# Attention weights transposed by head and multiplied with V in 32-column quarters, in a gated cross-attention and quantised feed-forward layer

**Profile.** The page is one execution under the profiler, slowest core; times in us unless marked ns, Lnnn a source line. Parts: engine busy times, 40 slices in busy tenths (PEclk is TensorE's granted clock), DMA queues, the critical chain, the costliest instruction groups (busy, mean ns, idle before and its releaser), DMA issues. The chain is left out here.

```text
span 1376.4 us, 20603 instructions
## 1 busy us (share of the span) xinstructions
PE 1313.2 (95%) x6566; PEld 847.0 (62%) x6614; DVE 1069.0 (78%) x1647; ACT 670.9 (49%) x910; POOL 343.8 (25%) x124
## 2 busy tenths in 40 slices
PE   6989999999999999999999997899999999799887
PEld 4677777778778778777777775344444444344333
DVE  5879779879878878977987975688888888755454
ACT  3444663564464465465456444444444444554452
POOL 4032233123123133223313321000000000067666
PEclk9999999999999999999999999899999999999999
DMA  7553223223134233322322302355445544399995
GB/s 232 200 185 102 68 98 102 66 98 119 49 100 131 60 102 103 95 79 98 109 71 98 109 20 96 136 201 209 185 189 198 198 176 172 134 359 361 357 365 218
DMA packets 47748, 208.17 MB, mean 151 GB/s; under 512 B 11126, under 2 KB 11638, under 8 KB 35447
## 3 DMA queue, kind: packets, MB, share of 16 engines
q1 hardware_dynamic: 47719, 207.79, 42.7%
HBM read 120.59 MB, written 84.61 MB: 149 GB/s over the span
## 5 line engine op out<-in xcount | busy, mean ns | idle before, releaser
L429 POOL TENSOR_TENSOR Pr<-Pr,ri 128x1232 f32<-128x1232 f32 x64 | 144.2, 2254 | 591.4 <-DVE ri L1056 591.4
L673 PE MATMUL work<-xqT,W_T 128*128 128x512 bf16 x998 | 233.0, 383 | 3.5 <-ACT xqT L878 1.6
L673 PEld LDWEIGHTS work<-xqT,W_T 128*128 128x128 bf16 x1024 | 97.7, 98 | 127.7 <-DVE hs L1245 12.6
L587 PE MATMUL work<-PT,Vbd 103*128 103x512 f32 (+1 forms) x384 | 175.9, 594 | 0.0
L707 PE MATMUL work<-Wd_T,hq 128*128 128x512 bf16 x689 | 157.5, 388 | 15.5 <-DVE hq L1295 14.4
L885 ACT ACTIVATE sil<-work,wsc 128x512 f32<-128x512 f32 x128 | 88.0, 688 | 122.3 <-PE work L673 120.4
L773 ACT ACTIVATE Pr<-Pr 128x1232 f32<-128x1232 f32 x64 | 78.9, 1232 | 115.1 <-DVE Pr L1043 115.1
L707 PEld LDWEIGHTS work<-Wd_T,hq 128*128 128x128 bf16 x704 | 69.2, 100 | 104.2 <-issue 23.4
L1033 DVE TENSOR_REDUCE mx<-score 128x8 f32<-128x616 f32 x128 | 100.4, 793 | 40.6 <-PE score L576 40.0
L452 POOL TENSOR_TENSOR y<-y,x 128x1024 f32<-128x1024 f32 x32 | 111.7, 3492 | 66.1 <-DVE y L1301 66.1
L1245 DVE SCALAR_TENSOR_TENSOR hs<-work,wsc,sil 128x512 f32<-128x512 f32 x128 | 94.5, 747 | 42.5 <-ACT sil L885 40.6
(11 more groups left out here) (137 smaller groups left out, 2486.8 us busy)
## 6 DMA issues: line engine op xcount, KB each, us to landing
hl<-h_dram SPq DMA_DIRECT2D x30, 1408.0 KB, 8.9
h_dram<-hs SPq DMA_DIRECT2D x60, 512.0 KB, 3.3
Kbd<-kimg_dram SPq DMA_DIRECT2D x15, 1232.0 KB, 6.8
xs<-in_x SPq DMA_DIRECT2D x16, 1024.0 KB, 4.8
x_dram<-xs SPq DMA_DIRECT2D x16, 1024.0 KB, 8.6
x<-x_dram SPq DMA_DIRECT2D x16, 1024.0 KB, 5.2
out_x<-y SPq DMA_DIRECT2D x32, 512.0 KB, 5.3
h_dram<-hs SPq DMA_DIRECT2D x30, 384.0 KB, 2.9
```

The lines of the kernel that those rows point to most:

```text
L429: nc.gpsimd.tensor_tensor(pr, pr, ri[:, j % 2, :].unsqueeze(2).to_broadcast([P, H, KEYS]), ALU.mult).then_inc(p_made, 1)
L587: last = nc.tensor.matmul(work[:, g, :], Vbd[:w, 3 * g + r, :], PT[:w, 3 * g + r, :], start=(r == 0), stop=(r == 2))
L673: last = nc.tensor.matmul(psum, W_T[:, k, kb, it * P:(it + 1) * P], xqT[:, half, kb, :], start=(kb == 0), stop=(kb == DB - 1))
```

**Starting point.**

| What | Value |
|---|---|
| median of 3 runs | 1378.05 us (1377.46 to 1380.34) |
| profiled execution, span | 1376.4 us |
| PE (TensorE matmul) busy | 1313.2 us, 95% |
| PEld (TensorE weight load) busy | 847.0 us, 62% |
| DVE (VectorE) busy | 1069.0 us, 78% |
| ACT (ScalarE) busy | 670.9 us, 49% |
| POOL (GpSimd) busy | 343.8 us, 25% |
| mean granted TensorE clock | 0.986 of full speed |

**Reference program.**

```python
# x (4, 2048, 512), ctx (4, 77, 512), 16 heads of 32, all float32; H, DK = 16, 32
query = split_heads(layernorm(x) @ wq.T + bq)
key_h = split_heads(ctx @ wk.T + bk)
value = split_heads(ctx @ wv.T + bv)
scores = einsum('bhqd,bhkd->bhqk', query, key_h) / sqrt(DK)
attn = softmax(where(mask == 0, -1e9, scores))
a = merge_heads(einsum('bhqk,bhkd->bhqd', attn, value)) @ wo.T + bo
x = x + tanh(g_xattn) * a
# then x + tanh(g_ffn) * FFN(layernorm(x)): activations and weights rounded to 8 bits,
# gate and up to 1408 columns, silu(gate) * up, rounded again, and down to 512
```

**Patch.** P is transposed head by head, 16 times 77 columns in place of 12 times 103 or 102, with four 128-token blocks each. ScalarE copies two heads (two banks) at a time, so there are 8 copies of 77 x 1024 in place of 12 of 103 x 512, and the four banks make two pairs in place of four single buffers. V stays as it was computed, keys by features, without an image; each head's V (77 x 32) is multiplied alone, and its 32 output rows go to their own quarter of the partitions, so a group of four heads is four matmuls without accumulation in place of three that accumulate. The building of the image and its small DMAs go, and two SBUF tiles get other places (the weight buffer `wbf` and `PT`).

```diff
+        Vb [KEYS, D] f32 in place of Vbd [VP, NT, P];  PT [KEYS, H, TOK] in place of [ROWS, NT, TOK]
+        wbf, _ = place(w_end, ("wbf", [P, I], bf16))          # over raw
...
             def load_v(c):
-                sp.dma_start(Vbd[:].rearrange("p t d -> p (t d)"),
-                             at_index(vimg_dram, 1, batch_of(c))).then_inc(v_loaded, 16)
+                sp.dma_start(Vb[:], at_index(v_dram, 1, batch_of(c))).then_inc(v_loaded, 16)
...
-            for j, r, k0, k1, p0, p1 in pieces():
-                for b in range(B):
-                    sp.dma_start(v_tiles[p0:p1, b, :, r, j * DK:(j + 1) * DK],
-                                 v_heads[k0:k1, b, :, j, :]).then_inc(vpiece, 16)
+            sp.dma_start(Vb[:], v_sb[:, 0, :]).then_inc(v_loaded, 16)
+            sp.dma_start(v_dram, v_sb[:]).then_inc(v_out, 16)
...
                 if load_raw:
-                    sp.wait_ge(w_bytes, 2 * c)
+                    sp.wait_ge(w_mm, c)
                     load_raw()
...
             def transpose_p(c, a, b, after_queries=True):
                 for n in range(a, b):
-                    if n >= 4:
-                        pe.wait_ge(pt_ev, NT * c + n - 3)
+                    if n >= 2:
+                        pe.wait_ge(pt_ev, HP * c + n - 1)
                     elif after_queries:
-                        pe.wait_ge(q_lo, 4 * c + 5 + n)
+                        pe.wait_ge(q_lo, 4 * c + 6 + 2 * n)
...
-                    lo, w = CUTS[n % 3]
-                    lo += (n // 3) * GK
-                    for j in range(4):
-                        last = nc.tensor.transpose(work[:w, n % 4, j * P:(j + 1) * P], Pr[:, j, lo:lo + w],
-                                                   ident[:])
+                    for h in (2 * n, 2 * n + 1):
+                        for j in range(4):
+                            last = nc.tensor.transpose(work[:KEYS, h % 4, j * P:(j + 1) * P],
+                                                       Pr[:, j, h * KEYS:(h + 1) * KEYS], ident[:])
                     last.then_inc(pt_mm, 1)
...
             def values(c, g, weight_blocks=None):
-                pe.wait_ge(pt_ev, NT * c + 9 + g)
+                pe.wait_ge(pt_ev, HP * c + 7 + g // 2)
...
-                for r, (lo, w) in enumerate(CUTS):
-                    last = nc.tensor.matmul(work[:, g, :], Vbd[:w, 3 * g + r, :], PT[:w, 3 * g + r, :],
-                                            start=(r == 0), stop=(r == 2))
+                for j in range(HG):
+                    h = HG * g + j
+                    last = nc.tensor.matmul(work[j * DK:(j + 1) * DK, g, :], Vb[:, h * DK:(h + 1) * DK],
+                                            PT[:, h, :], start=True, stop=True)
                 last.then_inc(o_mm, 1)
...
-                transpose_p(c - 1, 0, 4)
+                transpose_p(c - 1, 0, 3)
                 scores(c, 0)
-                transpose_p(c - 1, 4, 8)
+                transpose_p(c - 1, 3, 6)
                 scores(c, 1)
-                transpose_p(c - 1, 8, NT)
+                transpose_p(c - 1, 6, HP)
...
             def p_out(c, a, b):
                 for n in range(a, b):
-                    act.wait_ge(pt_mm, NT * c + n + 1)
-                    w = CUTS[n % 3][1]
-                    nc_a.activation(PT[:w, n, :], work[:w, n % 4, :], ACT.Copy).then_inc(pt_ev, 1)
+                    act.wait_ge(pt_mm, HP * c + n + 1)
+                    two = 2 * (n % 2)
+                    nc_a.activation(PT[:, 2 * n:2 * n + 2, :], work[:KEYS, two:two + 2, :],
+                                    ACT.Copy).then_inc(pt_ev, 1)
...
-                p_out(c - 1, 0, 4)
+                p_out(c - 1, 0, 2)
                 weight_bytes(c - 1, 2 if count == 2 * D else 1, count)
-                p_out(c - 1, 4, NT)
+                p_out(c - 1, 2, HP)
```

More of the change, by code:

```diff
@@ L42 @@
 HK = H * KEYS
[L43 to L46, removed]
+HP = H // 2
 EPS = 1e-5
@@ L112, in build @@
         W_T, Wd_T, w_end = place(w_at, ("W_T", [P, 2, DB, I], bf16), ("Wd_T", [P, IB, D], bf16))
-        (raw, wi8, wbf, WqT_hi, WqT_lo, WoT_hi, WoT_lo, Kbd, Vbd, at) = place(
+        (raw, wi8, WqT_hi, WqT_lo, WoT_hi, WoT_lo, Kbd, Vb, at) = place(
             w_end,
-            ("raw", [P, I], f32), ("wi8", [P, I], i8), ("wbf", [P, I], bf16),
+            ("raw", [P, I], f32), ("wi8", [P, I], i8),
             ("WqT_hi", [P, DB, D], f32r), ("WqT_lo", [P, DB, D], f32r),
@@ L120, in build @@
             ("Kbd", [P, 2, G, GK], f32r),
-            ("Vbd", [VP, NT, P], f32))
+            ("Vb", [KEYS, D], f32))
+        wbf, _ = place(w_end, ("wbf", [P, I], bf16))
+        PT_at = at
+        PT, at = place(at, ("PT", [KEYS, H, TOK], f32))
         xnT_at = at
@@ L127, in build @@
         qT_hi, qT_lo, at = place(at, ("qT_hi", [P, DB, TOK], f32r), ("qT_lo", [P, DB, TOK], f32r))
-        PT_at = at
-        PT, at = place(at, ("PT", [ROWS, NT, TOK], f32))
         Pr_at = at
@@ L142, in build @@
                                  ("swq", [P, DB, D], f32))
-        Vimg, _ = place(PT_at, ("Vimg", [VP, B, NT, P], f32))
         swo, sctx, bk_sb, bv_sb, _ = place(Pr_at, ("swo", [P, DB, D], f32), ("sctx", [KEYS, B, D], f32),
@@ L169, in build @@
         kimg_dram = nc.dram_tensor("kimg_dram", [P, B, 2 * G * GK], f32, kind="Internal").ap()
-        vimg_dram = nc.dram_tensor("vimg_dram", [VP, B, NT * P], f32, kind="Internal").ap()
+        v_dram = nc.dram_tensor("v_dram", [KEYS, B, D], f32, kind="Internal").ap()
         x2_dram = nc.dram_tensor("x2_dram", [CH, P, 4, D], f32, kind="Internal").ap()
@@ L181, in build @@
         set_mm, set_hi, set_ev, gates_made = map(sem, ("set_mm", "set_hi", "set_ev", "gates_made"))
-        kimg_out, vpiece, vimg_out, maskb_made, vzero = map(
-            sem, ("kimg_out", "vpiece", "vimg_out", "maskb_made", "vzero"))
+        kimg_out, v_out, maskb_made = map(sem, ("kimg_out", "v_out", "maskb_made"))
         x_loaded, k_loaded, v_loaded, x2_stored = map(sem, ("x_loaded", "k_loaded", "v_loaded", "x2_stored"))
@@ L225, in heads @@
             return ap.rearrange("p g (h k) -> p g h k", k=KEYS)
-        def pieces():
-            for j in range(HG):
-                for r, (lo, w) in enumerate(CUTS):
-                    a, b = max(lo, j * KEYS), min(lo + w, (j + 1) * KEYS)
-                    if a < b:
-                        yield j, r, a - j * KEYS, b - j * KEYS, a - lo, b - lo
         LN1 = 8
@@ L293, in _ @@
             sp.wait_ge(set_ev, 24)
[L294 to L297, removed]
-            for j, r, k0, k1, p0, p1 in pieces():
-                for b in range(B):
-                    sp.dma_start(v_tiles[p0:p1, b, :, r, j * DK:(j + 1) * DK],
-                                 v_heads[k0:k1, b, :, j, :]).then_inc(vpiece, 16)
-                    total += 16
+            sp.dma_start(Vb[:], v_sb[:, 0, :]).then_inc(v_loaded, 16)
+            sp.dma_start(v_dram, v_sb[:]).then_inc(v_out, 16)
             sp.wait_ge(kimg_out, 16)
             load_gate_up(0)
[L305 to L308, removed]
+            sp.wait_ge(v_loaded, 16)
+            sp.wait_ge(v_out, 16)
             sp.wait_ge(x_loaded, 32)
@@ L316, in store_x2 @@
                 sp.dma_start(at_index(x2_dram, 0, c), at_index(xs, 1, slot(c + 3, 3))).then_inc(x2_stored, 16)
-            sp.wait_ge(vimg_out, 16)
             def turn(c, load_raw=None, next_keys=True, next_x=True):
@@ L419, in _ @@
             nc.gpsimd.memset(Kimg[:].rearrange("p b a g k -> p (b a g k)").bitcast(i32), 0).then_inc(zero_made, 1)
-            pool.wait_ge(set_mm, 16)
-            nc.gpsimd.memset(Vimg[:].rearrange("p b t d -> p (b t d)"), 0.0).then_inc(vzero, 1)
             pool.wait_ge(gates_made, 3)
@@ L539, in transpose_p @@
                 for n in range(a, b):
-                    if n >= 4:
-                        pe.wait_ge(pt_ev, NT * c + n - 3)
+                    if n >= 2:
+                        pe.wait_ge(pt_ev, HP * c + n - 1)
                     elif after_queries:
-                        pe.wait_ge(q_lo, 4 * c + 5 + n)
+                        pe.wait_ge(q_lo, 4 * c + 6 + 2 * n)
                     else:
-                        pe.wait_ge(x2_made, 4 * c + n + 1 - 4)
-                    lo, w = CUTS[n % 3]
-                    lo += (n // 3) * GK
-                    for j in range(4):
-                        last = nc.tensor.transpose(work[:w, n % 4, j * P:(j + 1) * P], Pr[:, j, lo:lo + w],
-                                                   ident[:])
+                        pe.wait_ge(x2_made, 4 * c + 2 * n + 2 - 4)
+                    for h in (2 * n, 2 * n + 1):
+                        for j in range(4):
+                            last = nc.tensor.transpose(work[:KEYS, h % 4, j * P:(j + 1) * P],
+                                                       Pr[:, j, h * KEYS:(h + 1) * KEYS], ident[:])
                     last.then_inc(pt_mm, 1)
@@ L555, in weights @@
                 pe.wait_ge(w_int, block_no + 1)
```

(10 more changed lines are left out.)

**Predicted.** It took TensorE to bound the attention turns, busy 51.74 of 52.0 us. 1378 plus 27 for transposes and 16 for stalls, nothing from the product, made 1421 us; it predicted 1418, range 1345 to 1478.

**After the run.** The kernel now needs 2.4% more time.

The changed kernel takes 1412.78 us (1408.79 to 1414.66, 4 runs) against 1379.19 us (1377.46 to 1381.86, 4 runs) of the kernel before: a ratio of 1.0239, 95% interval 1.0218 to 1.026. It is 33.6 us slower.

A forecast was written before the change was run, and what follows sets the result against it.

The forecast's parts named there:

- the product: Product with V in 64 groups: column quarters issue in order, loading and layout changes take most of 26 us; nothing net.
- the transposes and stalls: Attention turns: 16 more transposes add 27 us in all, waits with two buffers in place of four add 16.
- switching the array's layout: Product with V, if all quarters stream together: some 25 us lost to changing the array's layout.
- That TensorE's time appears in the end sixteen times over: Attention turn, TensorE 51.74 of 52.0 us busy: what the change adds or takes there reaches the end sixteen times.
- The strongest way to faster: Product with V: four quarters stream together, 1.7 us less in 64 groups, 109 us; kernel near 1337 us; faster 0.28.
- The image of V: Start of the kernel: removing it frees DMA, which TensorE does not wait for there; counted as nothing.

**Why the prediction was right in its number and wrong in two of its steps.**

The prediction said 1418 us (1345 to 1478), slower at 0.68; the kernel takes 1412.8 us. The main cause it named for the loss holds: the kernel is slower because the transposes of P in each turn take 3.17 us longer. But two of its steps were wrong, and their errors largely cancelled. It counted nothing from the product, which relieved TensorE of about 95 us; and it let TensorE's time count in full, where only about 32 of these 95 us reached the end. The lower clock, which it did not have, took back about 11, and the transposes and stalls, for which it counted 43 us, cost 51.7. That the number came out within 6 us is partly luck.

**The transposes: right, and the main cause.** It counted 1.7 us a turn for 16 more transposes and 1 us for stalls, as only two pairs of buffers are left. The stretch from the first transpose of P to the first product grew from 8.02 to 11.19 us, by 3.17; in it TensorE's waits for VectorE and ScalarE grew from 0.26 to 1.27 us, which is the 1 us of stalls. All of the 3.17 us is paid. VectorE's chain of subtractions in the softmax begins by overwriting P, so it starts when the last transpose is done. With a quarter of the transposes and copies left out (and TensorE kept at work, so that the clock stayed up) the stretch fell by 1.5 us a turn and the kernel by 24.0 us (22.0 between the two traces), from 1401.6 to 1377.7 us, the time of the kernel before. Over all 16 turns the stretch costs 51.7 us. With only 48 transposes, as before the change, it is still 1.7 us a turn too long; that part is put down to working in two pairs of banks, and the other 1.5 us to the additional transposes and wider copies.

**The product: wrong in size.** It held likeliest that the four quarters (32 of the 128 output partitions each) issue in order and a group still takes 2.5 us. In the trace eight matmul records of 592 ns lie within 1.06 us, and the next step starts 1.00 us after the group, 1.5 us sooner than before. The four quarters run side by side: four records start within 0.02 us, and the other four about 0.45 us later. When two products more were put into the first quarter, each added 0.85 us ((2.69 - 1.00) / 2), so four in one quarter would take about 3.4 us, an estimate. The Trainium skill, TensorE: Matmul & The Clock Gate, section "The mechanism", says that a weight load for a row group that does not conflict, or into the background weight buffer, is pulled ahead of matmuls under way. The trace agrees that loads run ahead of matmuls: between 468.43 and 468.80 us all eight weight loads of a group have begun, but only four of its matmuls. It does not show the condition on row groups: the quarters here differ in columns, and their rows are the same 77. TensorE was thus relieved of about 95 us (1.48 us in 64 groups). The 25 us that the prediction set aside for switching the array's layout are shown by no run; 1.00 us a group against 0.85 us for one product leaves at most 0.15 us, or 10 us in 64 groups.

**That TensorE's time appears in the end sixteen times over: wrong behind the transposes.** The prediction read 51.74 of 52.0 us busy as TensorE setting the pace, which was true before. (The 52.0 us are a stretch of the trace; a turn took 49.81.) VectorE, 43.99 us busy in the same stretch, stood close behind. A score step is one of the eight portions in which TensorE computes a turn's scores; it needs banks that VectorE's subtraction of the maxima frees. Once the products were short, TensorE reached the sixth score step early and waited 2.57 us for the fourth subtraction, which follows 3 us of layer-norm statistics on VectorE. Three measurements show it. With the fourth group's product issued three times the kernel got no slower (1401.6 against 1412.8 us). Statistics 24.0 us shorter on VectorE took 32.2 us off the changed kernel and nothing off the kernel before (ratio 0.9999). And with the product made longer than before the change, 2.69 us a group, the kernel took 1445.8 us: 33 us more than after the change, while TensorE had 108 us more to do (1.69 x 64). With the clock kept up the stretch of products and scores became 2.1 us shorter a turn (16.46 to 14.36), not 5.9.

**The lower clock: not foreseen.** Behind the wait the granted clock was 0.56 of full speed in the 3.9 us of the next two score steps, which took 2.58 before (460.72 to 463.30); in the worse turns the projection went from 11.3 to 13.0 us too. With TensorE kept at work in the wait the kernel was 11.2 us faster, so this is about 11 us.

Together, added up over all 16 turns of the traces before and after: the stretches of transposes grew by 51.7 us, those of product and scores shrank by 26.3, the projections grew by 9.0, and the rest of the turns stayed the same. That is 34.3 us slower, against 33.6 in the medians. The clock's part lies in the second and third: in the trace with TensorE kept at work they are -32.4 and +3.4 us.

**The strongest way to faster** that the prediction named, all four quarters streaming together with 1337 us, did happen as a mechanism. It failed in the other half: the 109 us that it priced for the product were TensorE's time and not the turn's.

**The image of V** at the start: counted as nothing, and nothing it was. The first bias step of GpSimd starts at 88.29 us before and at 88.30 after.

**What to carry to other kernels.**

Before a saving on the busiest engine is counted in full, follow the next engine through the same stretch: here VectorE at 85% took over after a third of the saving. Work that stands in front of the chain of that next engine (here the transposes, which must end before P may be overwritten) is paid in full, so a change that lengthens it to shorten work behind it can lose although its total of work falls. And single buffers that are released one by one may hide more than pairs of the same space: with as many transposes as before, the stretch in pairs took 1.7 us a turn longer, though no run tried the changed kernel with single buffers.

**What the runs showed of the hardware.**

- Matmuls with 32 output columns in four different quarters overlap almost wholly even as float32 with two records each: eight records of 592 ns in 1.06 us, 24 in 2.78. In the same quarter they follow each other: 12 records, of which six in one quarter, in 2.76 us.
- A wait of 2.4 to 3.0 us between dense matmul work was followed by the lower clock in each of the 14 turns that had it, from about the end of the wait on or only in the projection behind it. With the wait cut to two of about 0.85 and 0.72 us in the same place it was four of 14, and the mean clock of the run was 0.983, near the 0.986 of before. Adding useless matmuls into a wait made the kernel faster by 11 us.
- The transposes take about the same time each at 103 columns as at 77: 16 of them take 1.67 us from first start to the next step before the change (442.21 to 443.88) and 1.72 us after it (458.97 to 460.69).
